# Score products of windowed attention issued tile by tile, with a projection between the tiles

## The diff under test

`scores` takes a tile number n (0 to 8) in place of a group, and issues 32 matmuls (64 records) in place of 96. The group's waits are spread: every step waits for its own tile's q and k (or for the packed EDGE tile), the first step of a group in issue order (`FIRST_OF`) waits until the last group is masked, and the last (`LAST_OF`) counts `s_done`. In PE's strings each `s` is replaced by three steps, with at least one step of 12 matmuls between them. In group 1 the EDGE tile is the last (`s3`, `s5`, `s4`). The strings of the other four engines stay as they were.

```diff
+FIRST_OF, LAST_OF = [0, 3, 6], [2, 4, 8]
...
-        def scores(b, g):
-
-            tiles = order[GT * g:GT * g + GT]
-            pe.wait_ge(qkv_out, at(b, QKV, max(q_use(8 * (n // 4) + 7) for n in tiles if n != EDGE)))
-            if EDGE in tiles:
+        def scores(b, n):
+
+
+            g, i = divmod(n, GT)
+            tile = order[n]
+            if tile == EDGE:
                 pe.wait_ge(packed, at(b, 4, 3))
-            pe.wait_ge(masked, at(b, NG, g - 1))
+            else:
+                pe.wait_ge(qkv_out, at(b, QKV, q_use(8 * (tile // 4) + 7)))
+            if n == FIRST_OF[g]:
+                pe.wait_ge(masked, at(b, NG, g - 1))
             hold(pe, held)
...
-            last.then_inc(s_done, 1)
+            if n == LAST_OF[g]:
+                last.then_inc(s_done, 1)
...
-                "M0 q0 q1 q2 q3 q4 q5 q6 q7 v0 v1 v2 M1 s0 v3 q8 q9 q10 q11 q12 q13 q14 q15 v4 v5 s1 a0 M2 v6 v7 a1 "
-                "s2 a2 q0+ q1+ q2+ W0 a3 q3+ q4+ q5+ a4 q6+ q7+",
-                "p6' v4 s1 a0 v5 a1 p7' v6 s2 v7 a2 q0+ q1+ q2+ a3 q3+ q4+ q5+ a4 q6+ q7+",
-                "v0+ p0 a5 v1+ s0+ p1 a6 v2+ p2 a7 v3+ q8+ q9+ q10+ q11+ p3 q12+ q13+ p4 a8 q14+ p5 q15+",
-                "v0 v1 p0' s0 p1' a5' v2 v3 q8 a6' p2' a7' q9 p3' a8' q10 q11 q12 p4' q13 q14 q15 v4 a0 v5 a1 s1 p5' "
-                "v6 v7 s2 a2 p6' a3 a4 p7' a5 p0 p1 a6 p2 a7 p3 a8 p4 p5 p6 p7 F0 F1 F2",
+                "M0 q0 q1 q2 q3 q4 q5 q6 q7 v0 s0 v1 s1 v2 M1 s2 v3 q8 q9 q10 q11 q12 q13 q14 s3 q15 v4 s5 v5 s4 a0 "
+                "M2 v6 s6 a1 v7 s7 q0+ s8 a2 q1+ q2+ W0 a3 q3+ q4+ q5+ a4 q6+ q7+",
+                "p6' s5 v4 s4 a0 v5 a1 s6 p7' s7 v6 s8 v7 a2 q0+ q1+ q2+ a3 q3+ q4+ q5+ a4 q6+ q7+",
+                "v0+ p0 s0+ a5 v1+ s1+ p1 s2+ a6 v2+ p2 a7 v3+ q8+ q9+ q10+ q11+ p3 q12+ q13+ p4 a8 q14+ s3+ p5 q15+",
+                "v0 s0 v1 s1 p0' s2 p1' a5' v2 v3 q8 a6' p2' a7' q9 p3' a8' q10 q11 q12 p4' q13 s3 q14 q15 v4 s5 a0 "
+                "v5 a1 s4 p5' s6 v6 s7 v7 s8 a2 p6' a3 a4 p7' a5 p0 p1 a6 p2 a7 p3 a8 p4 p5 p6 p7 F0 F1 F2",
```

## What the kernel has to compute

```python
xn = _layernorm(x, axis=-1)
return x + _L0_attn_ref(xn, w_qkv, w_out, b_out) + _L0_ffn_ref(xn, w_gate, w_up, w_down)
```

## Where the time went without the edit

| what | value |
|---|---|
| median of 3 runs | 2214.14 us (2213.77 to 2217.5) |
| profiled execution | 2211.99 us |
| span of its instructions | 2209.8 us |
| PE busy (matmuls) | 2152.9 us, 97% |
| VectorE, GpSimd, ScalarE busy | 75%, 55%, 30% |
| mean granted clock of TensorE | 0.998 |

### Profiler output for the unedited kernel

The page is one execution under the profiler, slowest core; times in us unless marked ns, Lnnn a source line. Parts: engine busy times, 40 slices in busy tenths (PEclk is TensorE's granted clock), DMA queues, the critical chain, the costliest instruction groups (busy, mean ns, idle before and its releaser), DMA issues.

```text
span 2209.8 us, 46872 instructions
## 1 busy us (share of the span) xinstructions
PE 2152.9 (97%) x16712; PEld 1045.1 (47%) x16712; DVE 1663.1 (75%) x3108; ACT 657.1 (30%) x1009; POOL 1219.6 (55%) x877
## 2 busy tenths in 40 slices
PE   4999999999999989999999999999999999999999
PEld 1445454544545444444444444444444444444444
DVE  7777878778687665778778777787787877878774
ACT  3233333333343322222222222222222232222221
POOL 3266767676675544555555555555555555555553
PEclk9999999999999999999999999999999999999999
DMA  9656666585756444333333433333334333343333
GB/s 270 175 124 177 156 148 180 125 198 127 181 151 167 131 137 129 78 90 80 87 83 79 94 75 85 89 81 87 83 77 91 78 87 84 77 92 76 87 74 68
DMA packets 449418, 251.82 MB, mean 114 GB/s; under 512 B 367282, under 2 KB 373938, under 8 KB 449300
## 3 DMA queue, kind: packets, MB, share of 16 engines
q1 hardware_dynamic: 448404, 246.99, 46.0%
q10 hardware_dynamic: 576, 2.10, 0.2%
q0 software_dynamic: 320, 0.97, 0.2%
HBM read 99.01 MB, written 59.77 MB: 72 GB/s over the span
## 4 chain that ended last, share of the span: by engine, by line
PE 89%; DVE 4%; issue 3%; DMA 1%; SPq 1%; POOL 1%; ACT 0%; DVEq 0%; POOLq 0%; ACTq 0%
PE acc L977 19%; PE prj L1345 7%; PE ops L1345 7%; PE prj L977 6%; PE acc L1326 5%; PE acc L1330 5%; PE acc L1327 5%; PE prj L1347 3%; PE ops L1347 3%; PE acc L1328 2%; PE sps L1328 2%; PE sps L1331 2%; PE acc L1331 2%; PE sps L1329 2%; PE acc L1329 2%
## 5 line engine op out<-in xcount | busy, mean ns | idle before, releaser
L977 PE MATMUL acc<-late 128*128 128x512 f16 x2304 | 518.8, 382 | 15.0 <-DMA late<-xh 10.4
L977 PEld LDWEIGHTS acc<-late 128*128 128x128 f16 x2304 | 220.9, 98 | 281.8 <-issue 21.2
L208 POOL TENSOR_TENSOR qk<-qk,xh 128x1408 f32<-128x1408 f32 x64 | 165.7, 2590 | 230.0 <-DVE qk L245 230.0
L1220 DVE SCALAR_TENSOR_TENSOR qk<-acc,row_gains,xh 128x512 f32<-128x512 f32 x64 | 48.0, 751 | 260.4 <-ACT xh L1285 260.4
L203 POOL TENSOR_TENSOR qk<-qk,xh 128x1024 f32<-128x1024 f32 (+1 forms) x128 | 177.5, 1387 | 111.1 <-DVE xh L224 111.1
L213 POOL TENSOR_TENSOR v<-qk,v 128x1408 f16<-128x1408 f32 x64 | 183.1, 2860 | 100.3 <-ACT v L255 100.3
L1345 PE MATMUL prj<-late,qk 128*128 128x512 f16 x704 | 214.6, 379 | 0.7 <-DMA qk<-v 0.7
L1345 PE MATMUL ops<-late,qk 128*128 128x512 f16 x704 | 214.6, 379 | 0.0
L255 ACT ACTIVATE v<-qk 128x1408 f16<-128x1408 f32 x64 | 88.1, 1377 | 367.4 <-POOL qk L208 367.4
L1326 PE MATMUL acc<-late,turned 128*128 128x512 f16 x512 | 194.0, 379 | 0.4 <-DVE qk L1220 0.4
L1330 PE MATMUL acc<-late,turned 128*128 128x512 f16 x512 | 194.0, 379 | 0.0
(11 more groups left out here) (158 smaller groups left out, 4440.8 us busy)
## 6 DMA issues: line engine op xcount, KB each, us to landing
normed<-late SPq DMA_DIRECT2D x64, 256.0 KB, 2.7
res<-in_L_attn_x SPq DMA_DIRECT2D x64, 256.0 KB, 3.1
attended<-res SPq DMA_DIRECT2D x64, 256.0 KB, 2.6
raw<-normed SPq DMA_DIRECT2D x64, 256.0 KB, 2.7
v<-attended SPq DMA_DIRECT2D x64, 256.0 KB, 2.7
out<-v SPq DMA_DIRECT2D x64, 256.0 KB, 2.0
late<-in_L_attn_x SPq DMA_DIRECT2D x62, 256.0 KB, 3.9
ready<-turned SPq DMA_DIRECT2D x36, 256.0 KB, 2.3
```

The lines of the kernel that those rows point to most:

```text
L208: pool.tensor_tensor(blocks(v), blocks(v), spread(s[3]), ALU.mult).then_inc(q["valued"], 1)
L977: last = pe.matmul(out, lhsT, rhs, start=(at == 0), stop=(at == n - 1))
```

## Forecast, written ahead of the run

The matmul engine (PE), busy 97% of the span, was taken as the bound. Switches +12.5, stutter -12.7, starvations -11.5 and -0.9, order around `p2` +2, head start +1 sum to -9.6 us: 2204.5 us on the median's scale, range 2196 to 2215.

## Timing with the edit

Run time stayed within half a per cent, down by 0.28%.

The changed kernel took 2206.11 us (median of 8 runs, 2201.11 to 2210.41) beside 2212.70 for the one before on the same chips (8 runs). The ratio is 0.9972 with a 95% interval of 0.9959 to 0.9985: 6.2 us faster, 3.3 to 9.1. The prediction had 9.6 us and a range of 2196 to 2215. Its profiled execution took 2204.8 us, 2202.7 of them the span.

What follows compares the result with a forecast made beforehand.

Steps and rivals of the forecast that it cites:

- The starvations: Four PE waits on "issue" in head and tail: three gaps and slow clock gone, -11.5 us; the fourth -0.9.
- the lead not kept: Head reaches the loop some 8 us earlier, but next batch's rows must be turned for `q0+`: 1 us given back.
- the fourth gap: 1.8 us "issue" wait in a tail attend step; half counted, -0.9, as VectorE's mask sets later attend steps' start.
- The switches: Two more tile-shape switches per group over 24 groups: 0.81 us a score step, +12.5 us in all.
- The stutter: Pauses inside the 192-record score bursts, gone with bursts of 64 records: -12.7 us, or 0 from the other side.
- sign of being wrong: Score steps differing by more than 0.1 us, "issue" above 5 us, or VectorE waits up by over 6.
- where PE arrives late at `q8`, it loses nothing: In the loop PE waits at `q8` for rows SyncE turns (0.95 us), so lateness there costs nothing.
- The order around `p2`: Loop group 0's last score step moves behind `p1`, so mask and evacuation make `p2` late: net +2, bounds 0 and +8.
- VectorE becomes late: Rival: the chain behind `m0+` takes its long form in all six groups, +6 to +8 for +2: 2212; 12%.
- The gaps go elsewhere: Rival: program layout shifts and PE starves in other places as often, without stutter: +3, 2217; 13%.

Runs made afterwards that it cites:

- Head alone: Only the head (batch 0) split as in the change, loop and tail with whole bursts, against the kernel before: 2207.31 us, ratio 0.9977.
- Tail alone: Only the tail (last batch) split as in the change, the rest with whole bursts, against the kernel before: 2206.99 us, ratio 0.9973.
- Splitting group 1 alone: Head and tail split, and in the loop only group 1 split as in the change: 2202.17 us, ratio 0.9958 to the kernel before.
- group 2: Head and tail split, and in the loop only group 2 split as in the change: 2199.92 us, ratio 0.9953 to the kernel before.
- both split and group 0 whole: The changed kernel with the loop's group 0 one burst again ahead of `p1`, groups 1 and 2 split: 2203.31 us, ratio 0.9953 to the kernel before.
- head and tail alone: Head and tail split as in the change, the loop with whole bursts, against the kernel before: 2201.72 us, ratio 0.9956.
- group 0 costs by itself: Head and tail split, and in the loop only group 0 split as in the change: 2205.16 us, ratio 0.9972 to the kernel before.
- the loop alone: Only the loop's two strings split as in the change, head and tail with whole bursts, against the kernel before: 2219.20 us, ratio 1.0027.
- the kernel with 384 records: Head and tail split, the loop's bursts whole, and each tile of the loop's group 0 scored twice: 2274.57 us.

## Review

### Why the prediction was right, and where it was not

**The starvations** (-11.5 and -0.9) are the gain, as forecast. Head alone gives 5.1 us. The prediction's terms for the head are -2.60 - 2.17 - 3.2 for the gaps and the clock, -0.3 for stutter, +1.6 for six more steps and +1 for the lead not kept, so -5.7. Tail alone gives 6.0, where its terms come to -2.25 - 1.3 - 0.9 + 1.6 - 1.3 (stutter) = -4.2. The mis-sized term is the fourth gap, of which I counted half because a mask was thought to come next. In the change's trace the lead grows by 5.5 us from the attend step of batch 6 to that of batch 7 (1.6 to 7.1); with that gap counted whole the terms give 5.1, and 0.4 have no name.

**The switches** (+12.5) were right: 0.79 to 0.83 us a step, 0.81 forecast. The rule of the Trainium skill, TensorEngine Tiling (Array Packing), Key Properties, that a mode change drains the engine, agrees with a price for each step, but read alone it would have given the wrong sign.

**The stutter** (-12.7) went nearly everywhere, though not wholly: the steps differ by up to 0.24 us, over the 0.1 that the prediction had named as a sign of being wrong, and some 1.1 us are left in the loop. The forecast failed at what this is worth: going isn't gaining. Most of it was in the loop's groups 1 and 2 (2.4 to 3.0 us a burst for 1.82). By the terms their split gives 10.6 us of stutter for 6.2 of steps, so 4.4. Splitting group 1 alone gave nothing and group 2 at most 2 us, and with both split and group 0 whole the gain over head and tail alone is 0.7. Each of these has an interval of some 3 us either way, but the change says the same: it is 3.5 us over head and tail alone, which is what group 0 costs by itself. With both split and group 0 whole, PE waits 9.1 us in the loop where it waited 4.5, mostly for VectorE's evacuation. That PE's saving is met by waits for others a little later was counted for the costs ("where PE arrives late at `q8`, it loses nothing") but not for the savings. The same slack has two sides.

**The order around `p2`** (+2) had the right mechanism, to the quick add: VectorE idle until `s2` ends, `p2` late in each iteration by 0.2 to 0.6 us. The add took 1.19 us in five of the loop's six iterations before, beside an operation of GpSimd, and 0.18 in all six after, with none beside it. PE's waits on VectorE from 130 to 720 us are 2.3 us, 0.7 before.

**The step that was not seen** is `s0+` right behind `p0`. The prediction checked each later score step for the copy that it needs (`q15` for `s5`), and not this one for `q7`. ScalarE's order puts that copy behind the work on the feed-forward weights, and PE waits 2.0 us in three iterations. It stands in the change and in the loop alone, where the half clock follows it. It is no part of the 3.5 us that group 0 costs by itself: there PE's waits are no longer than without the split, and the steps have next to no stutter to pay for them. The loop's terms gave about 0: -11.1 of stutter, +9.4 for 36 more steps, and +2. Run alone it costs 6.0 us, and its profiled execution has 1.5 for the half clock and 1.3 in the tail on top; in the change it costs 3.3, by the leads at the `ve` steps. There PE's waits are 3.2 us longer than before (7.5 for 4.3), where the forecast had 2.

**Net**: -9.6 forecast, -6.2 measured. The change's profiled execution, 7.1 us faster by its span, has the head at -4.9 (terms -5.7), the loop at +3.3 (terms +0.3) and the tail at -5.5 (terms -4.2). So the difference is the loop, less what the tail gave on top. Of the rivals, "VectorE becomes late" came closest in kind, though its engine was ScalarE as much. "The gaps go elsewhere" did not happen to the change; but the run with shifted code shows that its mechanism is real, and I had given it 13% on the ground that all gaps followed 192 records. That was necessary and not enough. Whether the changed kernel is immune to such a shift was not tried; one split tail, that of the kernel with 384 records, lies 384 instructions further on and does not starve.

### What to carry to other kernels

When an engine waits for nothing that the profile shows, count the instructions that it issued just before: a burst of a few hundred tiny ones outruns the supply, and putting work of a few us between its parts costs a fraction of one gap. Split bursts where they starve, and leave those alone that run clean, since each part costs a switch and moves who waits for whom; but know that a clean burst is clean only where its code now lies. And before a tiny change is judged by its time, shift the code by some instructions: here that alone was worth 44 us, seven times the effect under study.

### What the runs showed of the hardware that was not expected

- 128 more instructions ahead of unchanged code made a kernel of 2212 us 44 us slower, by 17 waits without a releaser in the loop (0.8 to 2.8 us) and the half clock behind them.
- Such waits recur at the same matmul in every iteration of a loop, and end 1.2 to 1.6 us after a 16 KB packet of the instruction queue.
- The half clock also stood behind a wait for another engine of 1.55 and of 1.74 us, and behind one of 1.10 it did not.
- In a burst of 384 matmul records the gaps stand 127 records, 254 instructions, apart, and last 2.1 to 3.2 us.
- The same 128 records take 1.35 to 1.56 us at one place of the loop and 1.92 to 2.20 at another; what makes the difference is open. DMA is not it alone: in the kernel before, a clean burst ran at a DMA share of 0.85.
